# The register with the down product's offset, loaded at the head of the step

## The chip, the cores and the metric

The kernel runs on one core of one Trainium2 chip. The metric is the device time of one execution in microseconds. The kernel before took 288.21 us, the median of three runs (287.12 to 288.33).

## What is computed

The reference adds two layers to x, of 8 sequences of 256 tokens with 256 features each. The first is a linear attention with 16 heads and a decay for each head. The second, where the change lies, is a mixture of 8 experts: each token goes through one expert, the one with the largest router value, and the expert's output is scaled by that value.

```python
route = jax.nn.sigmoid(x @ router_w)
max_ind = jnp.argmax(route, axis=1)
for e in range(num_experts):
    mask = (max_ind == e)[:, None]
    h = jax.nn.silu(x @ gate_w[e]) * (x @ up_w[e])
    out = out + jnp.where(mask, h @ down_w[e], 0.0)
out = out * max_prob
```

Here x is normalised, gate_w and up_w are 256 x 512 for each expert, down_w is 512 x 256, and all is fp32.

## The kernel before

The kernel first runs the attention over eight sequences. While it does, it sorts the tokens by expert into a table in DRAM, sorted_rows. Then it works through 23 slots. A slot is 128 rows of that table that belong to one expert. Which expert is known only at run time: a small table in SBUF, slot_w, holds for each slot the column at which its expert's weights begin in w_exp, and slot_row the first row to read. An engine that needs the weights loads a register from slot_w (weights_of, L252 to L256) and uses it as an offset. Ahead of that load stands settle (L225), which increments a semaphore that nobody waits for, so that the waits ahead of it belong to an instruction of their own and not to the load.

Each slot goes through TensorE in five parts. xs_turn (L1477) transposes the slot's rows, which SyncE fetched (load_xs, L330). gate2 (L1488) and up2 (L1504) are the two products with 512 columns. For slots from 6 on they run as three passes of fp32r halves (split_passes, L1465: L1468, L1471, L1474), and their weights come from w_hi and w_lo. ScalarE fills w_hi (g_high L661, u_high L665) and VectorE w_lo (g_low L1081, u_low L1086), each from an offset of its own register. h_turn (L1517) transposes the product of the two, hh, and ScalarE copies that out as hT (hT_out, L682). down (L1524) is the product with down_w, four matmuls with 256 columns each straight from w_exp, which the trace shows as eight (L1531). So in the split slots TensorE itself needs the offset for down alone. VectorE then combines the result with x (combine, L1100) and GpSimd scatters it to the output (store, L478).

The order of the work is written out by hand for every engine. Slots 0 to 5 stand one by one. The others run in expert_pipeline (L263): a loop over pairs 3 to 10, two steps to a pair, and then two steps behind the loop. A step for slot s calls the listed parts, each with its shift: on TensorE gate2(s), h_turn(s-1), up2(s), xs_turn(s+1), down(s-1). Below, "first step" is the one for the pair's even slot and "second step" the one for its odd slot; the loop's branch follows the second. In the loop the semaphore counts that are waited for are worked out in registers, so that TensorE's queue also holds register operations, with the lines of the helpers that ask for them: ready (L234), landed (L237), freed (L243) and the loop itself (L269). Several parts of one instruction stream carry each of these lines.

```python
            expert_pipeline(pe, [(gate2, 0), (h_turn, -1), (up2, 0), (xs_turn, 1), (down, -1)])
```

Of the kernel before, what the change touches and what calls it, by code (L numbers as in the profile page):

```python
# [34 lines left out]
def lightning_block(nc, x, log_decay, wq, wk, wv, wo, wg1, wg2, norm_w, router_w, gate_w, up_w, down_w, out):  # L35
    B, N, D = x.shape
    H = log_decay.shape[0]
    HD = D // H
    E, _, F = gate_w.shape
    T = B * N // P  # L40
    NP = B
# [22 lines left out]
    with ExitStack() as ctx:  # L64
# [8 lines left out]
        def sem(name):  # L73
            if name not in sems:
                sems[name] = ctx.enter_context(nc.semaphore(name))
            return sems[name]
# [143 lines left out]
        def reached(eng, name, n):  # L220

            if n > 0:
                eng.wait_ge(sem(name), n)

        def settle(eng):  # L225
            eng.sem_inc(sem("waited"), 1)
# [6 lines left out]
        def ready(eng, name, s, per=1, extra=0):  # L233
            eng.wait_ge(sem(name), s.index() * per + per + extra)  # L234
# [4 lines left out]
        def freed(eng, name, s, back=2):  # L239
            n = s.index() - back + 1  # L240
            if isinstance(n, int) and n <= 0:
                return
            eng.wait_ge(sem(name), n)  # L243
# [8 lines left out]
        def weights_of(eng, value_load, s):  # L252
            if s.known():
                eng.wait_ge(sem("slot_w"), 1 if s.index() < EARLY else 2)
            settle(eng)
            return value_load(slot_w[0:1, bass.ds(s.index(), 1)], min_val=0, max_val=(E - 1) * EW)  # L256

        assert (SLOTS - 1) % 2 == 0
# [4 lines left out]
        def expert_pipeline(eng, parts):  # L263

            def step(s, n):
                for part, shift in parts:
                    if n is None or 0 <= n + shift < SLOTS:
                        part(s.later(shift))
            with eng.Fori(FIRST // 2, (SLOTS - 1) // 2) as pair:  # L269
                step(Slot(pair, 0), None)  # L270
                step(Slot(pair, 1), None)
            for n in (SLOTS - 1, SLOTS):
                step(Slot(n // 2, n % 2), n)
# [248 lines left out]
        def _(act):  # L522
# [132 lines left out]
            def g_high(s):  # L655
                if s.known() and s.index() == SPLIT:
                    reached(act, "v_ps", 2 * NP)
                    act.wait_ge(sem("w_exp"), 16 * 3 * E)
                held["w"] = weights_of(act, nc.scalar.value_load, s)
                freed(act, "gate2_ps", s, back=1)  # L660
                nc.scalar.activation(wx_hi[:, 0:KC * F], w_exp[:, bass.ds(held["w"], KC * F)], ACT.Copy).then_inc(sem("g_high"), 1)  # L661
# [97 lines left out]
        def _(dve):  # L759
# [318 lines left out]
            def g_low(s):  # L1078
                held["w"] = weights_of(dve, nc.vector.value_load, s)
                ready(dve, "g_high", s, extra=-SPLIT)  # L1080
                nc.vector.tensor_tensor(wx_lo[:, 0:KC * F], w_exp[:, bass.ds(held["w"], KC * F)],  # L1081
                                        wx_hi[:, 0:KC * F].bitcast(F32), ALU.subtract).then_inc(sem("g_low"), 1)
# [152 lines left out]
        def _(pe):  # L1235
# [252 lines left out]
            def gate2(s):  # L1488
                w = None if split(s) else weights_of(pe, nc.tensor.value_load, s)
                ready(pe, "xsT", s)  # L1490
                if s.known() and s.index() == 0:
                    pe.wait_ge(sem("w_exp"), 16 * 3 * E)
                freed(pe, "sg", s, back=1)
                if split(s):
                    ready(pe, "g_high", s, extra=-SPLIT)
                    split_passes(SB[0], s, lambda c: slice(c * F, (c + 1) * F),
                                 lambda: ready(pe, "g_low", s, extra=-SPLIT)).then_inc(sem("gate2_ps"), 1)
                    return
                for c in range(KC):
                    ins = nc.tensor.matmul(SB[0], xsT[s.half][:, c, :], w_exp[:, bass.ds(w + c * F, F)],  # L1500
                                           start=(c == 0), stop=(c == KC - 1))
                ins.then_inc(sem("gate2_ps"), 1)
# [14 lines left out]
            def h_turn(s):  # L1517
# [3 lines left out]
                    ins = nc.tensor.transpose(SB[2][:, c * P:(c + 1) * P], hh[s.half][:, c * P:(c + 1) * P], ident[:])  # L1521
                ins.then_inc(sem("hT_ps"), 1)

            def down(s):  # L1524
                w = weights_of(pe, nc.tensor.value_load, s)
                ready(pe, "hT", s)
                freed(pe, "yo", s, back=1)
                if s.known() and s.index() == 0:
                    reached(pe, "og", NP)
                for c in range(FC):  # L1530
                    ins = nc.tensor.matmul(OT[:, 0:D], hT[s.half][:, c, :], w_exp[:, bass.ds(w + GU + c * D, D)],  # L1531
                                           start=(c == 0), stop=(c == FC - 1))
                ins.then_inc(sem("down_ps"), 1)
# [80 lines left out]
            attn_out(NP - 1, 1)  # L1614
            up2(slot(1))
            down(slot(0))
            xs_turn(slot(2))
            ranks(NP - 1)
# [3 lines left out]
            up2(slot(2))  # L1622
            xs_turn(slot(3))
            down(slot(1))
            gate2(slot(3))
            h_turn(slot(2))
            up2(slot(3))
            xs_turn(slot(4))
            down(slot(2))
            gate2(slot(4))  # L1630
            h_turn(slot(3))
# [6 lines left out]
            xs_turn(slot(6))  # L1638
            down(slot(4))

            expert_pipeline(pe, [(gate2, 0), (h_turn, -1), (up2, 0), (xs_turn, 1), (down, -1)])


# [20 lines left out]
```

## Time and profile before

| | before |
|---|---|
| median of three runs | 288.21 us (287.12 to 288.33) |
| the profiled execution | 288.36 us, its span from first to last instruction 286.7 us |
| TensorE, matmuls | 263.1 us busy, 92% |
| TensorE, weight loads | 209.1 us, 73% |
| VectorE | 199.0 us, 69% |
| ScalarE | 144.0 us, 50% |
| GpSimd | 79.9 us, 28% |
| mean granted TensorE clock | 0.994 of full speed |

The rows below come from one profiled execution. PE is TensorE's matmuls and PEld its weight loads, DVE VectorE, ACT ScalarE, POOL GpSimd, SP SyncE. A "q" behind the name (PEldq) marks what that engine's queue carries out itself: register operations, branches, semaphore instructions, loads of registers. These are not counted as busy. A matmul that is pipelined behind another overlaps it, so the weight loads show better where TensorE stands still. "issue" is time in which an engine waited for nothing that the profile shows.

### The profile page before, as it was taken

Reading aid. Unit: us, or ns where it says so; the run is one execution under the profiler, and the core shown is the slowest. Engines: PE = TensorE matmul, PEld = TensorE weight load, DVE = VectorE, ACT = ScalarE, POOL = GpSimd, SP = SyncE. Lnnn points to the kernel's source line nnn. Section 1 sums busy time; section 2 is a strip of 40 time slices with the busy share of each in tenths; the row PEclk is TensorE's granted clock in tenths of the full one; section 3 lists DMA queues with packets and bytes.
Section 4 is the critical chain, followed back from the end, with each engine's and each line's share of the span. In section 5 each row is a group of like instructions: output and inputs, shape, how many; then the busy total and the mean of one; then the engine's idle time right before and its main releaser. Section 6 shows DMA issues by size and latency. Waiting matters only on the chain.

```text
span 286.7 us, 6926 instructions
## 1 busy us (share of the span) xinstructions
PE 263.1 (92%) x2048; PEld 209.1 (73%) x2049; DVE 199.0 (69%) x513; ACT 144.0 (50%) x304; POOL 79.9 (28%) x157
## 2 busy tenths in 40 slices
PE   5999999999999999997988999899999999999980
PEld 4997979788887979784554655678778778778760
DVE  7949487978888887779654521867687587777720
ACT  2654627355453546440532433756675676577530
POOL 5083113251606161413106711112111311221121
PEclk9999999999999999999999999999999999999997
DMA  6722404335161761531101431112101110111100
GB/s 202 242 80 87 152 3 127 131 113 185 56 243 38 256 199 66 157 105 42 39 19 59 171 116 37 39 37 57 43 25 41 40 47 24 57 51 37 35 0 0
DMA packets 18715, 24.78 MB, mean 86 GB/s; under 512 B 2769, under 2 KB 13410, under 8 KB 18690
## 3 DMA queue, kind: packets, MB, share of 16 engines
q1 hardware_dynamic: 15456, 19.18, 21.1%
q0 software_dynamic: 2112, 4.99, 4.8%
q10 hardware_dynamic: 1122, 0.30, 0.5%
q8 instruction: 14, 0.23, 0.3%
q14 instruction: 11, 0.09, 0.1%
HBM read 18.93 MB, written 6.45 MB: 88 GB/s over the span
## 4 chain that ended last, share of the span: by engine, by line
PE 75%; issue 8%; DVE 8%; ACT 2%; SPq 2%; DMA 1%; POOL 1%; DVEq 0%; ACTq 0%; POOLq 0%
PE OT L1531 13%; PE S L1241 8%; PE S L1337 6%; PE S L1471 6%; PE S L1474 5%; PE S L1468 5%; PE AO L1398 5%; PE XT L1241 4%; PE OT L1362 4%; DVE probs L880 3%; PE S L1521 3%; PE XT L1376 3%; PE AO L1414 3%; PE S L1500 2%; PE S L1290 2%
## 5 line engine op out<-in xcount | busy, mean ns | idle before, releaser
L478 POOL DMA_INDIRECT out<-kT,tok_u x23 | 24.9, 1083 | 94.3 <-DVE kT L1100 93.7
L1531 PE MATMUL OT<-w_exp,qb 128*128 x184 | 44.7, 386 | 5.4 <-issue 4.6
L1531 PEld LDWEIGHTS OT<-w_exp,qb 128*128 128x128 f32 x184 | 33.2, 190 | 12.1 <-issue 8.4
L880 DVE TENSOR_TENSOR probs<-S,decay 128x1024 f32<-128x1024 f32 x32 | 37.8, 1218 | 4.6 <-PE S L1337 4.4
L1081 DVE TENSOR_TENSOR w_lo<-w_exp,w_hi 128x1024 fp32r<-128x1024 f32 x17 | 20.8, 1225 | 20.8 <-ACT w_hi L661 20.8
L661 ACT ACTIVATE w_hi<-w_exp 128x1024 fp32r x17 | 18.0, 1059 | 29.3 <-PE S L1474 29.3
L1468 PE MATMUL S<-w_hi,xT 128*128 128x512 f32 x68 | 26.1, 464 | 0.0
L682 ACT ACTIVATE qb<-S 128x512 f32<-128x512 f32 x23 | 13.5, 586 | 22.9 <-PE S L1521 22.9
L1093 DVE SCALAR_TENSOR_TENSOR probs<-S,vx,probs 128x512 f32<-128x512 f32 x23 | 17.1, 744 | 9.0 <-PE S L1513 7.4
L1471 PE MATMUL S<-w_hi,xT_low 128*128 128x512 f32 x68 | 21.4, 396 | 0.5 <-DVE xT_low L1073 0.5
L1474 PE MATMUL S<-w_lo,xT 128*128 128x512 f32 x68 | 21.2, 393 | 0.0
L1362 PE MATMUL OT<-probs,vx 128*32 128x128 f32 x512 | 20.2, 278 | 0.7 <-DVE probs L880 0.2
L1086 DVE TENSOR_TENSOR w_lo<-w_exp,w_hi 128x1024 fp32r<-128x1024 f32 x17 | 20.6, 1214 | 0.0
L1337 PE MATMUL S<-qb,kT 32*128 32x256 f32 x256 | 18.3, 399 | 1.8 <-DVE probs L880 1.8
L551 ACT ACTIVATE qb<-XT,parity 128x512 f32<-128x512 f32 x16 | 10.1, 684 | 19.5 <-PE XT L1241 19.5
L1100 DVE SCALAR_TENSOR_TENSOR kT<-OT,few,xn 128x256 f32<-128x256 f32 x23 | 11.1, 483 | 12.4 <-PE OT L1531 11.9
L447 POOL TENSOR_TENSOR qd<-q,q_decay 128x256 f32<-128x256 f32 x8 | 5.9, 732 | 47.1 <-ACT q L552 47.0
L472 POOL DMA_INDIRECT sorted_rows<-pay,pos x16 | 16.4, 1024 | 8.8 <-issue 8.5
L665 ACT ACTIVATE w_hi<-w_exp 128x1024 fp32r x17 | 18.0, 1056 | 0.0
L1362 PEld LDWEIGHTS OT<-probs,vx 128*32 128x32 f32 x512 | 12.2, 109 | 6.9 <-DVE probs L880 3.2
L1398 PE MATMUL AO<-w_o,onT 128*128 128x265 f32 x64 | 16.0, 389 | 0.0
L672 ACT ACTIVATE probs<-S,vx 128x512 f32<-128x512 f32 x23 | 15.6, 680 | 0.6 <-PE S L1500 0.6
(245 smaller groups left out, 581.4 us busy)
## 6 DMA issues: line engine op xcount, KB each, us to landing
w_exp<-in_L_ffn_gate_w SPq DMA_DIRECT2D x8, 512.0 KB, 4.0
w_exp<-in_L_ffn_up_w SPq DMA_DIRECT2D x8, 512.0 KB, 5.5
w_exp<-in_L_ffn_down_w SPq DMA_DIRECT2D x8, 512.0 KB, 7.1
vx<-sorted_rows SPq DMA_DIRECT2D x23, 134.0 KB, 2.1
xin<-in_L_attn_x SPq DMA_DIRECT2D x8, 256.0 KB, 2.8
sorted_rows<-pad_row POOLq DMA_DIRECT2D x5, 134.0 KB, 2.4
sorted_rows<-pad_row SPq DMA_DIRECT2D x4, 134.0 KB, 2.8
out<-kT,tok_u POOLq DMA_INDIRECT x23, 2.4
```

The costliest lines, as they stand in the source:

```text
L478: pool.indirect_dma_start(out=out_rows, out_offset=bass.IndirectOffsetOnAxis(ap=tok_u[s.half][:, 0:1], axis=0), in_=yo[s.half], in_offset= ...
L880: nc.vector.tensor_tensor(probs[t][:, c, :, :].rearrange("p (j a) s -> p j (a s)", a=2), S[:, :].rearrange("p (j x) -> p j x", j=4)[:, :, ...
L1081: nc.vector.tensor_tensor(wx_lo[:, 0:KC * F], w_exp[:, bass.ds(held["w"], KC * F)], wx_hi[:, 0:KC * F].bitcast(F32), ALU.subtract).then_in ...
L1086: nc.vector.tensor_tensor(wx_lo[:, KC * F:GU], w_exp[:, bass.ds(held["w"] + KC * F, KC * F)], wx_hi[:, KC * F:GU].bitcast(F32), ALU.subtra ...
L1241: ins = nc.tensor.matmul(dst, lhs, rhs, start=(i == 0), stop=(i == len(pairs) - 1))
L1337: ins = nc.tensor.matmul(SB[j][:, c * 2 * P:(c + 1) * 2 * P], kT[p % 2][r, c, t * P:(t + 1) * P], qb[p % 2][r, :, c, t * P:(t + 1) * P], s ...
L1362: ins = nc.tensor.matmul(OT[32 * j:32 * j + 32, cols], vx[p % 2][:, t, c * QS + j, a, :], probs[t][:, c, 2 * j + a, :], start=(a == 0 and ...
L1398: ins = nc.tensor.matmul(o[:, 0:AW], onT[:, c, t * P:(t + 1) * P], w_o[:, c, :], start=(c == 0), stop=(c == KC - 1))
L1468: nc.tensor.matmul(dst, xs_hi[s.half][:, c, :], wx_hi[:, cols(c)], start=(c == 0), stop=False)
L1471: nc.tensor.matmul(dst, xs_lo[s.half][:, c, :], wx_hi[:, cols(c)], start=False, stop=False)
L1474: ins = nc.tensor.matmul(dst, xs_hi[s.half][:, c, :], wx_lo[:, cols(c)], start=False, stop=(c == KC - 1))
L1531: ins = nc.tensor.matmul(OT[:, 0:D], hT[s.half][:, c, :], w_exp[:, bass.ds(w + GU + c * D, D)], start=(c == 0), stop=(c == FC - 1))
```

## The change

On TensorE, in the repeated slots, a new first part down_weights loads the register for the down product of slot s-1 ahead of gate2(s) and keeps it until down(s-1), which takes it from there. In the slots ahead of the loop down loads it itself, as before. The second edit is in weights_of, on all engines that call it: settle is now issued only where the slot is known when the program is built, so no longer inside the loops of TensorE, ScalarE and VectorE.

```diff
         def weights_of(eng, value_load, s):
             if s.known():
                 eng.wait_ge(sem("slot_w"), 1 if s.index() < EARLY else 2)
-            settle(eng)
+                settle(eng)
             return value_load(slot_w[0:1, bass.ds(s.index(), 1)], min_val=0, max_val=(E - 1) * EW)
...
+            held = {}
+
+            def down_weights(s):
+                held["w"] = weights_of(pe, nc.tensor.value_load, s)
+
             def down(s):
-                w = weights_of(pe, nc.tensor.value_load, s)
+                w = held.pop("w") if "w" in held else weights_of(pe, nc.tensor.value_load, s)
                 ready(pe, "hT", s)
                 freed(pe, "yo", s, back=1)
...
-            expert_pipeline(pe, [(gate2, 0), (h_turn, -1), (up2, 0), (xs_turn, 1), (down, -1)])
+            expert_pipeline(pe, [(down_weights, -1), (gate2, 0), (h_turn, -1), (up2, 0), (xs_turn, 1), (down, -1)])
```

## Rows read from the trace of the kernel before

**Rows 1.** The page: busy time by engine, and the chain that ended last.

```profile
PE 263.1 (92%) x2048; PEld 209.1 (73%) x2049; DVE 199.0 (69%) x513; ACT 144.0 (50%) x304; POOL 79.9 (28%) x157
...
PE 75%; issue 8%; DVE 8%; ACT 2%; SPq 2%; DMA 1%; POOL 1%; DVEq 0%; ACTq 0%; POOLq 0%
```

**Rows 2.** Waits, 184 to 270 us: who for whom, total us, times, longest.

```profile
ACT w_hi L661 <- PE S L1474: 29.3, 16, 2.2
DVE w_lo L1081 <- ACT w_hi L661: 16.8, 16, 1.1
PEld OT L1531 <- issue: 6.1, 9, 0.8
```

**Rows 3.** Timeline of PE's weight loads: start, duration, what, [idle ahead of it <- cause].

```profile
185.52 1.59 PEld L1531 LDWEIGHTS OT<-w_exp,qb 128*128 128x128 f32 x8 [0.72 <-issue]
...
196.51 1.59 PEld L1531 LDWEIGHTS OT<-w_exp,qb 128*128 128x128 f32 x8
...
202.50 1.59 PEld L1531 LDWEIGHTS OT<-w_exp,qb 128*128 128x128 f32 x8 [0.79 <-issue]
...
207.70 1.59 PEld L1531 LDWEIGHTS OT<-w_exp,qb 128*128 128x128 f32 x8
...
257.84 1.59 PEld L1531 LDWEIGHTS OT<-w_exp,qb 128*128 128x128 f32 x8 [0.40 <-issue]
```

**Rows 4.** PE's queue, second steps, by line: ns min/median/max, first to last start.

```profile
L243 PEldq ALU_OP  x1: 36/36/36, 200.9 to 200.9; - x1
L256 PEldq TENSOR_LOAD <-slot_w x1: 523/523/523, 201.4 to 201.4; - x1
L1531 PEldq FUSED_REGOPS  x4: 46/46/46, 202.4 to 202.8; - x4
...
L256 PEldq TENSOR_LOAD <-slot_w x1: 299/299/299, 257.0 to 257.0; - x1
```

**Rows 5.** Line L330, 195 to 215 us: SyncE's transfers of slot rows.

```profile
L330 SPq DMA_DIRECT2D vx<-sorted_rows x3: 337/338/341, 198.8 to 210.0; - x3
...
DMA to landing us min/median/max: 2.0/2.0/2.0
```

**Rows 6.** Timeline of all engines, 198 to 210 us, columns as in rows 3.

```profile
200.03 1.06 ACT L661 ACTIVATE w_hi<-w_exp 128x1024 fp32r x1 [1.47 <-PE S L1474]
...
200.99 0.58 ACT L682 ACTIVATE qb<-S 128x512 f32<-128x512 f32 x1
...
201.35 0.37 PEld L1485 LDWEIGHTS S<-ident,vx 128*128 128x128 f32 x2
...
206.98 0.58 ACT L682 ACTIVATE qb<-S 128x512 f32<-128x512 f32 x1
...
207.34 0.37 PEld L1485 LDWEIGHTS S<-ident,vx 128*128 128x128 f32 x2
...
209.32 0.41 PEld L1468 LDWEIGHTS S<-w_hi,xT 128*128 128x128 f32 x2
```

**Rows 7.** PE's queue in a first step, 206.15 to 208.6 us, by line.

```profile
L243 PEldq EVENT_SEMAPHORE  x2: 51/51/51, 207.3 to 208.2; - x2
L256 PEldq FUSED_REGOPS  x2: 42/96/151, 206.6 to 207.0; - x2
L256 PEldq TENSOR_LOAD <-slot_w x1: 299/299/299, 206.7 to 206.7; - x1
L1531 PEldq FUSED_REGOPS  x4: 46/48/51, 207.6 to 208.0; - x4
```

**Rows 8.** PE's queue behind a second step's down product, 202.9 to 203.8 us, by line.

```profile
L269 PEldq COMPARE_BRANCH  x1: 220/220/220, 203.0 to 203.0; - x1
L234 PEldq FUSED_REGOPS  x1: 46/46/46, 203.7 to 203.7; - x1
```

**Rows 9.** Windows: length, busy us of PE, PEld, DVE, ACT, POOL, PEclk, DMA share, GB/s.

```profile
201.39:201.91 0.52, 0.52 (x4) 0.24 (x2) 0.52 (x1) 0.52 (x2) 0.00 (x0) 1.00 0.32 111
202.55:202.85 0.30, 0.30 (x2) 0.27 (x3) 0.27 (x1) 0.30 (x1) 0.00 (x0) 1.00 0.00 0
```

## The prediction

> **What bounds the kernel now.** I began with the page: TensorE's products are busy for 92% of the span, and the chain that ended last is PE for 75% of it, with 8% called "issue", time in which an engine waited for nothing that the profile shows [rows 1]. The change touches only the repeated expert slots, so the question is what that issue time is there. The list of waits between 184 and 270 us, the loop's stretch, gives three facts [rows 2]. Nothing but "issue" holds up PE's weight loads, 6.1 us in 9 places, all ahead of the down product L1531 and none over 0.8. ScalarE stands idle until PE has finished a gate product (29.3 us), and VectorE until ScalarE is done (16.8 us): those two wait for PE and not PE for them. The timeline of PE's weight loads then shows where the nine are [rows 3]. Down products begin at 196.51 without a gap, 202.50 with 0.79, 207.70 without, and so on. The gap is in the second step of each of the 8 pairs, 0.40 at the least, and once in a first step, that of the loop's first pair (0.72). A step without a gap takes 207.70 - 202.50 = 5.20 us; the one ahead of it takes 202.50 - 196.51 = 5.99.
>
> **Why there is a gap.** The records of PE's own queue show it. In a second step [rows 4] xs_turn's operation L243, which waits for the slot's rows, runs at 200.9. The transfer of those rows is issued at 198.8 and takes 2.0 [rows 5]: the queue stood until they had landed. Then come settle, the load of slot_w at 201.4 (523 ns), and the address arithmetic of the down product from 202.4. TensorE's weights of xs_turn were through at 201.35 + 0.37 = 201.72 [rows 6], and it begins again at 202.50. In a first step [rows 7] the load (299 ns) follows its register operation of 206.6, and L1531's arithmetic runs at 207.6; TensorE's weights are through at 207.34 + 0.37 = 207.71 [rows 6]: the same chain is just hidden. So the load lies between the last wait of xs_turn and the down product, and that wait leaves it less time in the second step than it takes.
>
> That a wait holds the queue itself is not what the notes lead one to expect. The Trainium skill (Perfetto Trace Analysis, Sequencer Loop) says that an engine instruction is pushed into a queue and waits for its semaphores there, and TensorE: Matmul & The Clock Gate (the table at its head) gives that queue 64 places. If the sequencer were always so far ahead, the load would be done early wherever it stands and the change would bring nothing; the trace disagrees, since L243 and the load stand so close ahead of the product.
>
> **The change part by part.**
>
> *The load leaves the end of the step.* What down waits for next, once the load is away, is hT. In a second step ScalarE's L682 ends at 200.99 + 0.58 = 201.57 [rows 6]; the rows have landed at 200.9, and the few register operations behind that, about 0.1 us each, end before 201.57. In a first step L682 ends at 206.98 + 0.58 = 207.56, the first arithmetic of L1531 follows at 207.6 and the product at 207.70 [rows 3, 6, 7]. The same 0.14 puts the second step's down at 201.71, just when TensorE comes free. So hT and the end of xs_turn are late next, together, and the whole gap goes: nine gaps, 6.1 us [rows 2]. That the other engines bear 5.20 us in every step I take from a step that runs so: ahead of its gate split, at 200.03, ScalarE still idles 1.47 us [rows 6].
>
> *The load comes at the head, behind the previous down product and ahead of gate2's waits and matmuls.* Its price in the queue, from the register operation at 206.6 to the wait behind the assertion at 207.3, is 0.7 us: the load of 0.30, register operations of 0.04 and 0.15, and the time between them [rows 7]. As the starts are rounded I take 0.74. Queued behind it are the waits for sg and xsT and the gate product, and whoever needs gate2's result waits with them. The cover is the down product itself: from the first arithmetic of L1531 (207.6) to the gate's first weights (209.32) there are 1.72 us [rows 6, 7].
>
> In a second step the queue gets from L1531 at 207.6 to the wait for sg (L243) at 208.2 [rows 7]; with that wait and one operation more it is at the gate some 0.85 us behind the first L1531. 0.85 + 0.74 = 1.6 is under 1.72: nothing shows, and 0.1 us is left.
>
> In a first step, behind the loop's branch, the queue needs more: L1531 from 202.4, the branch at 203.0 for 220 ns, and by 203.7 it is at L234, behind the gate's matmuls [rows 4, 8]. The gate is in the queue some 1.2 us behind the first L1531. With the load 1.2 + 0.74 = 1.94 against 1.72: TensorE stands for 0.2 us ahead of the gate. The loop goes back 7 times: 1.5 us. The entry to the loop pays nothing, since L1468 is held there by xsT in any case, nor do the two steps behind the loop, where no branch is taken and the last of which waits for ScalarE.
>
> The bounds of that price: below, the load's register operation could be joined to the loop head's own and leave 0.1 us for each return, 0.7 in all; the head can't gain beyond nothing, as all it had was cover. Above, a load of 523 ns in place of 299 adds 0.22 to each. The long load is one during which DMA engines are busy (share 0.32 at 201.39); at 202.55, where the new load of a first step would stand, they are at 0.00 [rows 4, 9]. So I take 0.30.
>
> The notes put such a load lower: the Trainium skill (Runtime: NRT & Kernel Launch, Instruction fetch mechanics) gives about 200 ns for the load of a register. By that figure the 7 returns would cost an estimated 0.7 us less, but the trace disagrees, with 299 as the short load [rows 7].
>
> *settle goes, in the loop, on PE, ScalarE and VectorE.* On PE it is a part of the 0.5 us between L243 and the load [rows 4], inside the chain whose gap is already counted. On the other two it lies ahead of work that waits for PE or for ScalarE anyway [rows 2]: 0; without that cover it would be one short operation for each step.
>
> **Sum.** Against the profiled execution of 288.36: 288.36 - 6.1 + 1.5 = 283.8 us. The median of the runs shown is 288.21, so the profiled one is typical, and I leave the sum as it is.
>
> **The rivals.**
>
> *All of it hidden.* The queue's operations join, or run faster behind the branch: 288.4 - 6.1 = 282.3. For it: the shortfall is only 0.2 of 1.94. Against: the branch is there at every return.
>
> *Half of it given back.* At 5.20 us a step the stores of results fall elsewhere against the queue, and both heads meet them, with loads of 0.52. Each return costs 0.2 + 0.22 = 0.42, each of 8 second heads 1.6 + 0.22 - 1.72 = 0.1 at most; I take half of that. 2.9 + 0.4 = 3.3, so 288.4 - 6.1 + 3.3 = 285.6. A later landing of the rows would do the same at the other end, where down is ready only 0.7 us behind L243.
>
> *It doesn't do what it says.* The gap might belong to the late rows and not to the load; down would stand where it stands, 288.3. Against: where the load took 299 ns the gap is 0.40, where it took 523 it is 0.79 [rows 3, 4].
>
> *Slower.* The load might begin only when the matmuls ahead of it have been carried out. At the head these are the 1.6 us of the down product, and nothing would cover the 0.74 and the waits behind it: 0.9 us at each of 16 heads, 14.4, less 6.1, so 296.7. It decides from 6.1 / 16 = 0.38 us for each head. Against it: the load at 206.7 ran while the transposes ahead of it (weights at 207.34) had not begun [rows 6, 7].
>
> **How the numbers follow.** Forecast 0.60, all hidden 0.12, half given back 0.14, not the load 0.08, slower 0.06. The forecast's own bounds are 282.8 and 284.8. The range is 282.0 to 286.8: it takes in the first three cases and leaves 0.14 outside. A measurement of this kernel can tell about 0.5% from no change, 1.4 us. Faster by more: 0.60 + 0.12 + 0.14 = 0.86. Within: 0.08. Slower: 0.06.
>
> **What would show it.** In the waits of the loop's stretch the 6.1 us ahead of L1531 are gone. Ahead of the gate's L1468 "issue" appears 7 times with about 0.2 us, and only behind a branch. Two steps take 10.6 us together where they took 5.99 + 5.20. The loads at the heads take 0.30 us. It would be wrong if PE stands 0.7 us or more ahead of L1468 in both steps, if down waits for the rows (L330) or for hT, or if the loads take 0.5 at their new place.

## The result and the profile after

The kernel after takes 283.38 us, the median of six runs (282.72 to 284.46), beside 287.57 us for the kernel before on the same chip. The ratio is 0.987, with a 95% interval from 0.985 to 0.989: 4.2 us or 1.3% less. The profiled execution took 284.46 us, with a span of 282.8. A second profile of each kernel was taken later, and both are used below.

The page of the kernel after, busy time and chain, to be read beside [rows 1]:

```profile
PE 263.0 (93%) x2048; PEld 209.0 (74%) x2049; DVE 198.6 (70%) x513; ACT 143.9 (51%) x304; POOL 79.9 (28%) x157
...
PE 77%; DVE 7%; issue 7%; DMA 2%; ACT 2%; SPq 2%; POOL 1%; DVEq 0%; ACTq 0%; POOLq 0%
```

TensorE's work is the same to 0.1 us; it only stands still less. The waits of the kernel after between 184 and 270 us, beside [rows 2], say where:

```profile
ACT w_hi L661 <- PE S L1474: 25.1, 16, 2.1
DVE w_lo L1081 <- ACT w_hi L661: 18.1, 16, 1.3
PEld S L1468 <- issue: 2.1, 7, 0.3
```

No wait is left ahead of the down product, which now has line L1536. In its place stand 7 waits ahead of the gate product L1468, one for each return of the loop, of 2.1 us together. The timeline of PE's weight loads in the kernel after shows two steps, beside [rows 3]:

```profile
196.40 1.59 PEld L1536 LDWEIGHTS OT<-w_exp,qb 128*128 128x128 f32 x8
198.02 0.41 PEld L1468 LDWEIGHTS S<-w_hi,xT 128*128 128x128 f32 x2
...
201.61 1.59 PEld L1536 LDWEIGHTS OT<-w_exp,qb 128*128 128x128 f32 x8
203.49 0.30 PEld L1468 LDWEIGHTS S<-w_hi,xT 128*128 128x128 f32 x2 [0.29 <-issue]
...
206.97 1.59 PEld L1536 LDWEIGHTS OT<-w_exp,qb 128*128 128x128 f32 x8
208.59 0.41 PEld L1468 LDWEIGHTS S<-w_hi,xT 128*128 128x128 f32 x2
```

From 196.40 to 201.61 is 5.21 us, and from there over the branch to 206.97 it is 5.36. Before, the first of these two took 5.99 (202.50 - 196.51), its like in other pairs mostly 5.6 to 6.0, and the one over the branch 5.20. The row of 203.49 also shows that a gap is not all loss: behind it the gate's two weight loads take 0.30 us and not 0.41.

A measure that is freer of chance than the whole time is the loop's stretch, from the first weight load of down(4) to that of down(21), 17 steps later. It was 94.9 us in the first profile of the kernel before, 94.2 in the second, 90.0 in both profiles of the kernel after. So 4.2 to 4.9 us are gained there, and nothing behind it: from down(21) to the end it is 12.9 us in all four. What lies ahead of down(4) varies by more than 1 us from profile to profile, with the same instructions, and explains why single times differ from what the loop's stretch gives.

### The profile page after: what moved, and what is told of

Read it like the earlier page. It is cut to its first block, busy times and chain, and to the rows that moved or that the text cites. A ratio compares the mean times of both kernels' runs of the same rounds, so it can differ in the third digit from the quotient of the medians.

```text
span 282.8 us, 6878 instructions
## 1 busy us (share of the span) xinstructions
PE 263.0 (93%) x2048; PEld 209.0 (74%) x2049; DVE 198.6 (70%) x513; ACT 143.9 (51%) x304; POOL 79.9 (28%) x157
## 4 chain that ended last, share of the span: by engine, by line
PE 77%; DVE 7%; issue 7%; DMA 2%; ACT 2%; SPq 2%; POOL 1%; DVEq 0%; ACTq 0%; POOLq 0%
PE OT L1536 12%; PE S L1241 8%; PE S L1337 6%; PE S L1468 6%; PE S L1471 6%; PE S L1474 6%; PE AO L1398 5%; PE OT L1362 4%; PE XT L1241 4%; PE S L1521 3%; DVE probs L880 3%; PE XT L1376 3%; PE AO L1414 2%; PE S L1500 2%; PE S L1290 2%
## 5 line engine op out<-in xcount | busy, mean ns | idle before, releaser
L1536 PE MATMUL OT<-w_exp,qb 128*128 x184 | 44.1, 382 | 1.3 <-ACT qb L682 0.8
L1536 PEld LDWEIGHTS OT<-w_exp,qb 128*128 128x128 f32 x184 | 33.2, 190 | 6.1 <-issue 2.3
L1468 PE MATMUL S<-w_hi,xT 128*128 128x512 f32 x68 | 25.5, 455 | 0.0
L1362 PE MATMUL OT<-probs,vx 128*32 128x128 f32 x512 | 21.1, 288 | 0.4
L1362 PEld LDWEIGHTS OT<-probs,vx 128*32 128x32 f32 x512 | 12.8, 113 | 6.6 <-DVE probs L880 2.7
```

Source lines behind the costliest of these rows:

```text
L1362: ins = nc.tensor.matmul(OT[32 * j:32 * j + 32, cols], vx[p % 2][:, t, c * QS + j, a, :], probs[t][:, c, 2 * j + a, :], start=(a == 0 and ...
L1468: nc.tensor.matmul(dst, xs_hi[s.half][:, c, :], wx_hi[:, cols(c)], start=(c == 0), stop=False)
```

## The experiments

All took the kernel before, on their own chip, as the other side of the ratio. The three groups ran on three occasions, so the ratios are compared across groups and the microseconds only within one.

| kernel | time, us | before there | ratio, 95% interval | loop's stretch, us |
|---|---|---|---|---|
| settle alone left out | 285.86 | 287.24 | 0.994 (0.992 to 0.997) | 92.2 |
| load alone moved | 284.59 | 287.24 | 0.990 (0.987 to 0.993) | 90.8 |
| load behind the gate | 282.33 | 287.24 | 0.983 (0.980 to 0.986) | 89.0 |
| load ahead of the rows' wait | 282.68 | 287.24 | 0.984 (0.981 to 0.987) | 89.2 |
| two loads at the head | 291.67 | 287.72 | 1.013 (1.010 to 1.016) | 98.4 |
| the kernel after, again | 283.69 | 287.72 | 0.986 (0.983 to 0.988) | 90.0 |
| behind the gate, slots 1 to 4 too | 281.35 | 287.72 | 0.978 (0.976 to 0.981) | 89.1 |
| the kernel before, again | 287.99 | 287.72 | 1.0005 (0.999 to 1.002) | 94.2 |
| behind the gate, settle kept | 283.22 | 287.28 | 0.985 (0.982 to 0.988) | 88.8 |
| behind the gate, again | 283.12 | 287.28 | 0.985 (0.982 to 0.988) | 88.9 |
| slots 1 to 4 too, again | 281.48 | 287.28 | 0.981 (0.978 to 0.984) | 89.1 |

**Each edit by itself.** The first kernel makes only the edit in weights_of:

```diff
-            settle(eng)
+                settle(eng)
```

> The kernel before with one of the two edits: settle is left out in the loops, the load stays ahead of the down product. Theory (the load's chain, of which settle is 0.15 us, lies open between the rows' landing and the down product): each of the 9 gaps ahead of L1531 is 0.15 us shorter, so 4.8 us in place of 6.1, and the time is 1.3 us below that of before. Rival (settle is one instruction of 51 ns and is hidden): gaps of 5.6 to 6.1 us and 0 to 0.5 us gained.

The time fell by 1.4 us in the medians, 1.6 by the ratio, as the theory had it. In the profile more has gone: the gaps were to shrink from 6.1 to 4.8 us; they shrank to 3.3. Waits of this kernel between 184 and 268 us, and its loads of slot_w on PE between 184 and 271:

```profile
PEld OT L1531 <- issue: 3.3, 9, 0.4
...
L256 PEldq TENSOR_LOAD <-slot_w x17: 298/302/313, 184.5 to 270.2; - x17
```

None of the 17 loads is longer than 313 ns, where the kernel before had loads up to 547 (its median was 335). The gap can be taken apart. From the landing of the rows to the down product, less the load itself, the second steps of the kernel before take 1.02 to 1.07 us in both of its profiles, and those of this kernel 0.87 to 0.91: that is settle, 0.15 us. The rest of what the gaps lost is load. How large a gap is also hangs on how long ahead of the end of xs_turn's weights the rows land (0.78 to 0.92 us in most second steps): in the second profile of the kernel before, two loads of 305 and 310 ns stand ahead of gaps of 0.13 and 0.34, with the rows 1.20 and 1.03 ahead.

The second profile of the kernel before also tells what lies beside a long load. Its windows below cover one load each, of 310, 374 and 528 ns; the columns are those of [rows 9]:

```profile
201.71:202.02 0.31, 0.31 (x3) 0.27 (x2) 0.24 (x1) 0.31 (x1) 0.00 (x0) 1.00 0.00 0
212.77:213.15 0.38, 0.38 (x4) 0.19 (x2) 0.38 (x1) 0.38 (x2) 0.00 (x0) 1.00 0.21 55
245.73:246.26 0.53, 0.53 (x4) 0.26 (x2) 0.53 (x1) 0.53 (x2) 0.00 (x0) 1.00 0.63 232
```

The next to last column is the DMA engines' busy share: 0, 0.21, 0.63. The packets are those of the store queue, the results of an earlier slot on their way out. The kernel without settle misses them narrowly. One of its loads, and the 0.30 us behind it:

```profile
233.21:233.51 0.30, 0.30 (x3) 0.16 (x3) 0.30 (x1) 0.30 (x2) 0.00 (x0) 1.00 0.00 0
233.51:233.81 0.30, 0.30 (x3) 0.14 (x1) 0.30 (x1) 0.30 (x1) 0.00 (x0) 1.00 1.01 369
```

In all eight of its second steps the load ends 0.01 to 0.12 us ahead of the first such packet. Which loads meet them differs from one execution to another: in the second profile the gaps of the kernel before are

```profile
PEld OT L1531 <- issue: 5.0, 9, 0.7
```

and not 6.1. In the loop's stretch of the two profiles all 13 loads over 0.31 us overlap such packets, and of the 19 others one does, by 0.05 us. But it isn't a matter of these stores alone, nor of traffic as such. Ahead of the loop, in the first profile of the kernel before, a load of 494 ns lies in the first window below, in which the only packets are those of another queue, and one of 303 ns in the second, with the DMA engines at 0.83:

```profile
137.95:138.44 0.49, 0.49 (x7) 0.49 (x6) 0.08 (x1) 0.45 (x3) 0.00 (x0) 1.00 0.63 168
164.55:164.85 0.30, 0.30 (x2) 0.15 (x1) 0.00 (x0) 0.30 (x1) 0.30 (x1) 1.00 0.83 283
```

So what it is in the packets that lengthens a load was not found, and it wasn't tried by itself.

The loop's stretch of this kernel is 2.0 to 2.8 us shorter than in the two profiles of the kernel before, the medians only 1.4. Both of those profiles are of executions slower than the median (288.36 against 287.57, 288.47 against 287.99), so they may hold more long loads than most. What settle brings in the median execution beyond its own 9 x 0.15 is not shown.

The second kernel makes the other edit and keeps settle:

```diff
-                settle(eng)
+            settle(eng)
```

(this against the kernel after)

> The kernel after with the other edit alone: the load at the head, settle kept in all loops. Theory: settle makes the chain at the head 0.15 us longer. In second steps this uses up the room that was left (0.1 to 0.2 us), behind the branch it shows fully: 7 x 0.15 = 1.0 us above the kernel after, some 3.2 below before. Rival (the gain comes from settle on TensorE, ScalarE and VectorE, and the place of the load is worth little): the time is near that of before, within 1.5 us.

284.59 us, 2.65 below before where 3.2 was expected, with a loop's stretch 0.8 us above that of the kernel after where 1.0 was. The rival is out: the place of the load is worth more than settle. The waits ahead of the gate grew as the theory says, from 2.1 us:

```profile
PEld S L1468 <- issue: 2.9, 7, 0.5
```

0.8 us for 7 returns is 0.12 each, and there are still 7: the room in second steps takes settle in without a trace. In the loop's stretch of the profiles the two edits don't add up: settle alone brings 2.0 to 2.8 us, the load alone 3.4 to 4.1, both 4.2 to 4.9, as two edits would that shorten the same chain. In the medians they do (1.4 and 2.65 against 4.2 and 4.0), so with the caution above on the profiles of the kernel before this stays open.

**What the head costs.** The next kernel calls the load twice in down_weights, and nobody uses the second value:

```diff
                 held["w"] = weights_of(pe, nc.tensor.value_load, s)
+                weights_of(pe, nc.tensor.value_load, s)
```

> The kernel after with a second load of the same register at each head, whose value nobody uses. Theory (each load holds PE's queue for 0.74 us, used or not; the down product ahead of it covers 0.1 to 0.2 us more than one load in second steps and nothing more behind the branch): 7 x 0.74 + 8 x 0.57 = 9.7 us above the kernel after, some 293 us, with gaps ahead of L1468 in both steps. Rival (the queue goes on behind a load and only the user of the register waits): the time of the kernel after, within 1 us.

It is 8.0 us slower than the kernel after on the same chip. The queue does stand for a load that nobody uses, and the rival falls. Two neighbouring steps of this kernel, PE's weight loads:

```profile
198.62 0.30 PEld L1468 LDWEIGHTS S<-w_hi,xT 128*128 128x128 f32 x2 [0.54 <-issue]
...
204.63 0.30 PEld L1468 LDWEIGHTS S<-w_hi,xT 128*128 128x128 f32 x2 [0.93 <-issue]
```

Behind the branch the gap is 0.93 in place of 0.29, in second steps 0.54 in place of none. So the second load holds the queue for about 0.65 us (0.93 - 0.29), where 0.74 was expected, and the queue had about 0.1 us of room in second steps (0.65 - 0.54), as expected. In time the steps behind the branch take 6.02 in place of 5.36 us and second steps 5.60 in place of 5.20, so a gap of 0.54 costs 0.40: 7 x 0.66 + 8 x 0.40 = 7.8. The first of the two steps behind the loop, which the forecast left out, takes 5.48 in place of 4.84, and with its 0.64 the sum is the 8.4 us by which the loop's stretch grew. The forecast of 9.7 was too high by the load's price and by what a gap costs.

**Where the load costs nothing.** Two kernels move the part down_weights along the list, against the kernel after:

```diff
-            expert_pipeline(pe, [(down_weights, -1), (gate2, 0), (h_turn, -1), (up2, 0), (xs_turn, 1), (down, -1)])
+            expert_pipeline(pe, [(gate2, 0), (down_weights, -1), (h_turn, -1), (up2, 0), (xs_turn, 1), (down, -1)])
```

> The load goes between gate2 and h_turn in place of the head, all else as in the kernel after. Theory (what is left at the head is the queue's shortfall behind the branch, and the queue has over a microsecond of room behind the gate's matmuls): no gap ahead of L1468 or L1521, every step takes 5.20 us, 7 x 0.15 = 1.0 us below the kernel after. Rival (the gaps ahead of L1468 come from the branch itself): they stay at 0.28 us, and the time is that of the kernel after.

and, for the second, with the part between up2 and xs_turn:

```diff
+            expert_pipeline(pe, [(gate2, 0), (h_turn, -1), (up2, 0), (down_weights, -1), (xs_turn, 1), (down, -1)])
```

> The load goes between up2 and xs_turn: 0.7 us earlier in the queue than in the kernel before, but ahead of the wait for the slot's rows. Theory (load and rows' landing add up in the kernel before, and the load is what stands open): the load now runs while the rows are still on their way, down waits for hT alone, no gap ahead of L1531 or L1468: 1.0 us below the kernel after. Rival (the rows land late and the gap is theirs): the gaps ahead of L1531 stay, 0.6 us in second steps, and the time is that of the kernel before.

Both did as expected but for one step. PE's weight loads with the load behind the gate, a second step, the branch and a first step:

```profile
195.87 1.59 PEld L1536 LDWEIGHTS OT<-w_exp,qb 128*128 128x128 f32 x8
197.49 0.41 PEld L1468 LDWEIGHTS S<-w_hi,xT 128*128 128x128 f32 x2
...
201.08 1.59 PEld L1536 LDWEIGHTS OT<-w_exp,qb 128*128 128x128 f32 x8
202.69 0.41 PEld L1468 LDWEIGHTS S<-w_hi,xT 128*128 128x128 f32 x2
...
206.27 1.59 PEld L1536 LDWEIGHTS OT<-w_exp,qb 128*128 128x128 f32 x8
```

No gap is left here, and from the loop's third step on every step of it takes 5.18 to 5.21 us. So the 0.29 ahead of L1468 was the load's and not the branch's. What neither forecast has is a wait in the loop's second step:

```profile
190.42 0.20 PEld L1485 LDWEIGHTS S<-ident,vx 128*128 128x128 f32 x2 [0.52 <-issue]
```

There xs_turn waited 0.52 us for its rows. With the load ahead of the rows' wait it was 0.62, with a transfer of 2.95 us where others take 2.0 to 2.5. Three of the five profiles with the load behind the gate have this wait (0.42 to 0.57 us), two have not, and why was not found.

The fourth kernel is the sharper test of the reason for the gap before. It is to be set beside the kernel with settle alone left out, from which it differs only in where the load stands: one part further ahead, past nothing but xs_turn and its wait for the slot's rows. The gaps of 3.3 us ahead of the down product are gone, with the rows landing in other steps as late as before (at 200.1 for xs_turn's weights at 200.56, before at 200.9 for 201.35). The rows' wait and the load add up; from the third step on neither alone is late.

With the load behind the gate and settle back in all loops:

> The load behind the gate product, and settle kept in all loops. Theory (settle costs only where PE's queue is what TensorE waits for, and behind the gate the queue has room for 0.15 us more): the same time as the version without settle, within 0.4 us, and the loop's stretch from down(4) to down(21) 89.0 us. Rival (settle costs on ScalarE or VectorE, or by its semaphore's traffic): 1 us or more above it.

283.22 us beside 283.12 without settle, and loops of 88.8 and 88.9 us. Where the queue has room settle costs nothing that these times show, and nothing on ScalarE and VectorE. One place has no room: at the entry to the loop h_turn's weights come 0.23 us late without settle and 0.37 with it, in one profile of each. The other two runs of that group:

> The version with the load behind the gate product once more, on the chip of this batch: 0.983 of before, loop's stretch 89.0 us.

> The version that also loads early in slots 1 to 4, beside the one that doesn't, on one chip: 0.9 to 1.3 us below it, from the gap of slot 3 alone (its step took 6.41 us in place of 7.38); loop's stretch 89.0 us in both.

The first came out at 0.985, with 88.9 us. The second is taken up with the version it repeats, below.

**The same edit where the slots are written out.** The version that was meant to beat both adds, to the load behind the gate, one line ahead of each of xs_turn(slot(3)) to xs_turn(slot(6)):

```diff
             up2(slot(4))
+            down_weights(slot(3))
             xs_turn(slot(5))
             down(slot(3))
```

> The load behind the gate product as in the loop of e3, and in slots 1 to 4, which are written out, ahead of xs_turn and its wait for the rows. Theory: the one down product there that stands open behind late rows (slot 3, gap 0.80 us of weight loads, 0.57 of products) loses this gap, the others have none: 0.6 us below the version with the load behind the gate, about 281.7 us. Rival (the rows' landing sets all that follows there): nothing, 282.3 us.

281.35 us, the fastest of all. The step of slot 3, where the rows come late, first with the load behind xs_turn (the kernel of the third run) and then ahead of it:

```profile
172.32 0.20 PEld L1485 LDWEIGHTS S<-ident,vx 128*128 128x128 f32 x2 [1.33 <-DMA vx<-sorted_rows]
173.32 1.59 PEld L1536 LDWEIGHTS OT<-w_exp,qb 128*128 128x128 f32 x8 [0.80 <-issue]
```

```profile
171.64 0.20 PEld L1485 LDWEIGHTS S<-ident,vx 128*128 128x128 f32 x2 [1.16 <-DMA vx<-sorted_rows]
171.84 1.59 PEld L1536 LDWEIGHTS OT<-w_exp,qb 128*128 128x128 f32 x8
```

The wait for the rows stays, the 0.80 behind it is gone. The forecast had 0.6 us for it. On one chip the two versions take 283.12 and 281.48 us: 1.6 less in the medians, more than the 0.9 to 1.3 expected, and 1.1 by the ratios (0.985 and 0.981). The profiles show 0.9 in this step (6.2 and 7.0 us). They also differ by 1.8 us ahead of any changed instruction, as profiles do, so what the medians show beyond the 0.9 can't be called the edit's.

The kernel before once more:

> The kernel before once more, for a second profile: how much of the loop's 94.9 us (down(4) to down(21)) and of the 6.1 us ahead of L1531 is the same from one execution to another. If the loads of second steps take 0.42 to 0.55 us again: 94 to 95 us. If that was chance: 93 us, with gaps of 0.4 to 0.5.

It came out between the two: four of its eight second steps have loads of 0.45 to 0.53 us, one of 0.37, the others 0.30. And the kernel after once more:

> The kernel after, for comparison on the chip of this batch. By the runs so far 0.987 of before, about 283.4 us; the loop's stretch, from down(4) to down(21), 90.0 us as in its first profile.

It took 283.69 us, 0.986 of before, with 90.0 us in the loop.

## Why the prediction was right

*The place of the gap and its cause*: right. In the loop nothing stands ahead of down any more. The kernel with the load ahead of the rows' wait, beside the one without settle, shows the cause itself: two things in line, the landing and the load.

*What is late next*: right. In the kernel after the timeline of all engines has, for a second step,

```profile
200.90 0.58 ACT L682 ACTIVATE qb<-S 128x512 f32<-128x512 f32 x1
...
201.25 0.37 PEld L1485 LDWEIGHTS S<-ident,vx 128*128 128x128 f32 x2
```

and down's weights at 201.61: hT is there 0.13 ahead and TensorE is through with xs_turn at 201.62. Steps without a gap take 5.18 to 5.22 us, as the first steps did.

*The nine gaps, 6.1 us*: right as an amount of that one execution. The second profile has 5.0, with the same instructions. The sum was made against a profiled execution near the slow end of its runs (288.36 against a median of 287.57 on the later count), which the prediction took for typical.

*The head, 7 x 0.2 = 1.5 us*: the mechanism was right, 7 waits and only behind the branch, and the size was off. As a gap it measured 0.29, as time 0.15 (5.36 less 5.21), 1.05 us in all. What failed is the step from the shortfall of the queue to time: behind a gap ahead of the gate TensorE makes up 0.12 to 0.14 us, whatever its size. The gaps of 0.29, 0.42, 0.54 and 0.93 in the kernels above cost 0.15, 0.29, 0.40 and 0.81. The shortfall itself was put slightly low. PE's queue behind the branch in the kernel after, beside [rows 8]:

```profile
L256 PEldq TENSOR_LOAD <-slot_w x1: 300/300/300, 202.6 to 202.6; - x1
...
L269 PEldq FUSED_REGOPS  x1: 78/78/78, 202.4 to 202.4; - x1
...
L234 PEldq FUSED_REGOPS  x1: 42/42/42, 203.2 to 203.2; - x1
L234 PEldq ALU_OP  x1: 36/36/36, 203.4 to 203.4; - x1
```

The load's own register operation is joined to the loop head's, which grew from 50 to 78 ns, as the lower bound had it; but L234's now stands ahead of the gate's matmuls (203.2), where before it stood behind them (203.7). With L1536's first operation at 201.5 the gate's weights come 2.0 us later, against 1.94 expected.

*The load's length at its new place, 0.30*: right, for all of the loads in the loop:

```profile
L256 PEldq TENSOR_LOAD <-slot_w x16: 296/302/313, 186.3 to 265.8; - x16
```

The 200 ns which the prediction set beside it are given in the Trainium skill (Runtime: NRT & Kernel Launch, Instruction fetch mechanics) for a launch's registers, which come from HBM. These loads read a table in SBUF, so the two are not the same load.

*settle*: right that it costs only on PE, in the open chain, 0.15 us a gap. The prediction gave it no number of its own. What it missed is that leaving settle out also moves the load against the stores: with it out alone, no load of that profile was a long one. Whether that holds in the median execution, which gained 1.4 us, is open.

*The sum*: 4.6 us against 4.2 measured, and 4.2 to 4.9 in the loop. The mechanism was right in its main parts. That the sum came so close is in part luck: the second profile's gaps were smaller than 6.1 and the head was cheaper than 1.5, and the two errors went against each other.

## What to carry over

Whoever loads a register for an engine should ask where the engine's own queue waits, and put the load ahead of that wait and behind work that is long. Right behind a wait it adds to it; at the head of a step it is covered only by what was issued last, and a taken branch eats of the same cover; behind a large product and ahead of a wait it was free here. The test is cheap: double the load and see which steps grow.

## What the runs showed of the hardware

- A register load of 0.30 us took 0.37 to 0.55 when it overlapped the stores of the loop. Ahead of the loop it took 0.49 beside one queue's packets and 0.30 beside others, so busy DMA engines are not the whole condition.
- A second load held PE's queue for about 0.65 us with the arithmetic and the assertion around it, though nobody used its value.
- Gaps of 0.29 to 0.93 us ahead of the gate's weight loads cost 0.12 to 0.14 less than their length. The first two loads behind such a gap took 0.30 in place of 0.41, which is 0.11 of it.
